# Depthwise convolution one image at a time with 384 columns a matmul, and GpSimd adding both E tiles of six pairs

### What is the reference?

```python
h = group_norm1(x, n1_g, n1_b)                       # over all channels and pixels of an image
f = dwconv(h, w3, b3) + dwconv(h, w5, b5) + dwconv(h, w7, b7)   # depthwise, same padding
g = sigmoid(conv1x1(f, gate_w, gate_b))
x = x + conv1x1(f * g, proj_w, proj_b)
h = group_norm1(x, n2_g, n2_b)
q, k, v = conv1x1(h, q_w, q_b), conv1x1(h, k_w, k_b), conv1x1(h, v_w, v_b)   # N = 9216 pixels
attn = softmax(q.T @ k * 64 ** -0.5)                  # per image, 9216 x 9216
return x + (attn @ v.T).T
```

### What does the change do?

It works on one image at a time: matmuls take the four windows of one image (4 x 96 = 384 columns) where they took the same window of two. The channel groups, not the windows, now lie on the four groups of partitions, so there are half as many convolution matmuls; edge rows are zeroed by VectorE (image 0) and GpSimd (image 1) after ScalarE scales channel by channel; the band matrices need 8 rows of weights instead of 40 and are a quarter in size. Image 0's convolution waits for its own norm alone. The 1x1 weights come transposed from the host. Pixels are permuted by window, the same for keys and queries. In attention, for pairs 12, 15, 18, 21, 31 and 34 of a block GpSimd adds both E tiles and VectorE none.

```diff
-COLS = 4
-CSET = 2 * COLS
-NSET = C // CSET
-BAND_ROWS = 3
+GROUPS, COLS = 4, 4
+NK = C // GROUPS
+NSET = NK // COLS
+WN = WINDOWS * W
+TAP_COLS = NK * KW
+BAND_ROWS = 4
 BAND_GROUPS = WROWS // BAND_ROWS
-TAP_COLS = C * KW
+BOTH = (12, 15, 18, 21, 31, 34)
...
@@ SyncE
+            load_rows(1)
...
-            for s in range(NSET):
-                put_convolved(s)
-                if s:
-                    sp.wait_ge(f_out[(s - 1) % 2], 64 * ((s - 1) // 2 + 1))
-                    get_convolved(0, s - 1)
+            for q in range(NSET):
+                put_convolved(0, q)
+                if q:
+                    written(q - 1)
+                    get_convolved(0, q - 1)
+            written(NSET - 1)
             get_convolved(0, NSET - 1)
+            for q in range(NSET):
+                put_convolved(1, q)
@@ GpSimd
+            for k in range(NSET):
+                for e, w in enumerate((0, WINDOWS - 1)):
+                    pool.wait_ge(rows_scaled, NK + COLS * (k + 1))
+                    at = xr[:, 1, COLS * k:COLS * k + COLS, w, PAD:PAD + W]
+                    nc.gpsimd.tensor_tensor(at, at, edges[:, e:e + 1].unsqueeze(2).to_broadcast([P, COLS, W]), ALU.mult
+                                            ).then_inc(xr_ready, 1)
...
                 pool.wait_ge(adda_free, NSLOT + NPAIR * n + p)
+                if p in BOTH:
+                    nc.gpsimd.tensor_tensor(accA[:, n % 2, :], accA[:, n % 2, :], E[:, slot_of(n % 2, p), 1, :], ALU.add
+                                            ).then_inc(both_added, 1)
+                    pool.wait_ge(both_added, len(BOTH) * n + BOTH.index(p) + 1)
                 nc.gpsimd.tensor_tensor(accA[:, n % 2, :], accA[:, n % 2, :], e, ALU.add).then_inc(adda_free, 1)
@@ ScalarE
+            def scale_rows(b, k):
+                at = xr[:, b, k, :, PAD:PAD + W]
+                nc.scalar.activation(at, at, ACT.Identity, bias=aff1[:, b, 1, k:k + 1], scale=aff1[:, b, 0, k:k + 1]
+                                     ).then_inc(rows_scaled, 1)
...
             for i in range(BAND_GROUPS):
                 take_bands(i)
-                if i == BAND_GROUPS - 3:
-                    root(0)
...
+            for b in range(B):
+                root(b)
+                act.wait_ge(aff_ready, b + 1)
+                for k in range(NK):
+                    scale_rows(b, k)
@@ VectorE
-                    if p + 1 < NPAIR:
+                    if p + 1 < NPAIR and p + 1 not in BOTH:
                         add_b(n, p + 1)
...
             joint_kernel()
+            dve.wait_ge(const_ready, 4)
+            row_masks()
             row_stats(0)
-            weight_norms()
-            row_stats(1)
-            for s in range(NSET):
-                take_convolved(s)
+            row_norm(0)
+            for k in range(NSET):
+                mask_rows(k)
+            row_stats(1)
+            take_convolved(0)
+            row_norm(1)
+            nc.vector.tensor_copy(ident16[:], ident[:]).then_inc(const_ready, 1)
+            weight_norms()
+            for s in range(1, 2 * NSET):
+                take_convolved(s)
@@ TensorE
+            for i in range(BAND_GROUPS):
+                for k in range(BAND_ROWS):
+                    for g in range(GROUPS):
+                        a = nc.tensor.matmul(ps[GRP * g:GRP * g + GRP, i, k * TAP_COLS:(k + 1) * TAP_COLS],
+                                             shifts[0:K_ROWS, BAND_ROWS * i + k, :], wsum[0:K_ROWS, g * TAP_COLS:(g + 1) * TAP_COLS],
+                                             start=True, stop=True, tile_position=(0, GRP * g))
+                a.then_inc(bands_ps, 1)
...
-                for k in (0, 1):
-                    for dx in range(KW):
-                        for g in range(WINDOWS):
-                            rows = slice(GRP * g, GRP * g + GRP)
-                            for h in range(COLS):
-                                c = CSET * s + COLS * k + h
-                                a = nc.tensor.matmul(
-                                    ps[GRP * h:GRP * h + WROWS, 4 * (s % 2) + g, k * B * W:(k + 1) * B * W].rearrange(
-                                        "p (b x) -> p b x", b=B),
-                                    bands[rows, c * KW + dx, :], xr[rows, :, c, dx:dx + W],
-                                    start=(dx == 0), stop=(dx == KW - 1), tile_position=(GRP * g, GRP * h))
+                for dx in range(KW):
+                    for g in range(GROUPS):
+                        rows = slice(GRP * g, GRP * g + GRP)
+                        for h in range(COLS):
+                            k = COLS * q + h
+                            a = nc.tensor.matmul(
+                                ps[GRP * h:GRP * h + WROWS, 4 * (s % 2) + g, 0:WN].rearrange("p (w x) -> p w x", x=W),
+                                bands[rows, k * KW + dx, :], xr[rows, b, k, :, dx:dx + W],
+                                start=(dx == 0), stop=(dx == KW - 1), tile_position=(GRP * g, GRP * h))
                 a.then_inc(conv_ps, 1)
...
+            convolve(0, 0)
+            convolve(0, 1)
+            pe.wait_ge(conv_out, 1)
+            stats(2, core, STAT1_BANK[1])
+            pe.wait_ge(var_ready, 2)
+            convolve(0, 2)
+            convolve(0, 3)
+            for q in range(NSET):
+                convolve(1, q)
+            pe.wait_ge(conv_out, 2 * NSET)
```

More of the change, by code:

```diff
@@ L163, in program @@
         x_ready = sem("x_ready")
-        xr_in = [[sem(f"xr_in{b}{q}") for q in range(QUARTERS)] for b in range(B)]
+        xr_in = [[sem(f"xr_in{b}{q}") for q in range(NSET)] for b in range(B)]
         cw_in = sem("cw_in")
@@ L168, in program @@
         shifts_ready = sem("shifts_ready")
-        w_zero = sem("w_zero")
+        rowp_in = sem("rowp_in")
+        rows_scaled = sem("rows_scaled")
         wsum_ready = sem("wsum_ready")
@@ L391, in _ @@
                     sp.wait_ge(v_ps, NCH * (b + 1))
-                    for s in range(NSET):
-                        get_convolved(b + 1, s)
+                    written(2 * NSET - 2)
+                    written(2 * NSET - 1)
+                    for q in range(NSET):
+                        get_convolved(b + 1, q)
                 with sp.Fori(1, NCH - 1) as ii:
@@ new lines, in _ @@
+            nc.gpsimd.affine_select(out=band, in_=band, compare_op=ALU.not_equal, fill=1.0, base=0,
+                                    pattern=[[-1, WROWS], [1, GRP]], channel_multiplier=-1).then_inc(pool_step, 1)
+            pool.wait_ge(pool_step, 3)
+            nc.gpsimd.affine_select(out=band, in_=band, compare_op=ALU.is_ge, fill=0.0, base=KW - 1,
+                                    pattern=[[0, WROWS], [0, GRP]], channel_multiplier=-1).then_inc(pool_step, 1)
+            pool.wait_ge(pool_step, 4)
@@ L415, in _ @@
[L415 to L423, removed]
@@ L662, in joint_kernel, with row_masks @@
-            def joint_kernel():
-                dve.wait_ge(cw_in, 32)
-                dve.wait_ge(w_zero, 1)
-                both = [slice(at, at + KW + 1) for at in (0, BETA_ROW)]
-                for r in both:
-                    last = nc.vector.tensor_tensor(wsum[r, :], wraw[r, 0, :], wraw[r, 1, :], ALU.add)
-                chain(last)
-                for r in both:
-                    last = nc.vector.tensor_tensor(wsum[r, :], wsum[r, :], wraw[r, 2, :], ALU.add)
-                chain(last)
-                for at in (0, BETA_ROW):
-                    r = slice(at, at + KW)
-                    last = nc.vector.tensor_tensor(wsum[r, :], wsum[r, :], wraw[r, 3, :], ALU.mult)
-                last.then_inc(wsum_ready, 1)
+            def row_masks():
+                chain(nc.vector.tensor_reduce(fold[:], ident[:].rearrange("p (g i) -> p i g", g=GROUPS), AX.X, ALU.add))
+                nc.vector.tensor_reduce(edges[:, 0:1], fold[:, 0:PAD], AX.X, ALU.add)
+                nc.vector.tensor_reduce(edges[:, 1:2], fold[:, WROWS + PAD:WIN], AX.X, ALU.add)
+                chain(nc.vector.tensor_reduce(edges[:, 2:3], fold[:, PAD:PAD + WROWS], AX.X, ALU.add))
+                chain(nc.vector.tensor_scalar(edges[:, 0:2], edges[:, 0:2], -1.0, 1.0, ALU.mult, ALU.add))
+                nc.vector.tensor_scalar(core[:], ones[:], edges[:, 2:3], None, ALU.mult).then_inc(core_ready, 1)
@@ L678, in weight_norms @@
+            def joint_kernel():
+                dve.wait_ge(cw_in, 16)
+                r = slice(0, K_ROWS)
+                chain(nc.vector.tensor_tensor(wsum[r, :], wraw[r, 0, :], wraw[r, 1, :], ALU.add))
+                nc.vector.tensor_tensor(wsum[r, :], wsum[r, :], wraw[r, 2, :], ALU.add).then_inc(wsum_ready, 1)
             def weight_norms():
-                dve.wait_ge(mat_in, 32)
+                dve.wait_ge(nat_in, 32)
                 dve.wait_ge(prm_in, 16)
                 for k in (0, 1):
-                    nc.vector.tensor_reduce(wstat[:, k:k + 1], wnat[:, WQ + k, :], AX.X, ALU.add,
```

(136 more changed lines are left out.)

155 lines of the change are left out of this document (63 added, 92 removed).

### Where does the old version spend its time?

How to read it: one execution, slowest core, us unless ns; L and a number is a source line. 1 busy time by engine, 2 the same in 40 slices (tenths; PEclk the granted TensorE clock), 3 DMA queues, 4 the chain that set the end, 5 groups by cost and what they waited for, 6 DMA issues and landing times.

```text
span 2980.6 us, 57612 instructions
## 1 busy us (share of the span) xinstructions
PE 2831.4 (95%) x21297; PEld 971.8 (33%) x21297; DVE 2506.4 (84%) x3038; ACT 2258.7 (76%) x2362; POOL 1767.1 (59%) x1436
## 2 busy tenths in 40 slices
PE   6657999999999999999998899999999999999998
PEld 3433333333333333333332333333333333333332
DVE  4137999999999999999956899999999999999984
ACT  5016788888888888888886678888888888888887
POOL 1013566666666666666665466666666666666666
PEclk9878999999999999999998999999999999999999
DMA  4222010000000000000001000000000000000000
GB/s 125 59 56 65 13 37 10 10 10 10 10 10 10 10 10 10 10 10 10 8 5 43 8 8 10 10 10 10 10 10 10 10 10 10 10 10 10 11 11 4
DMA packets 47715, 53.11 MB, mean 18 GB/s; under 512 B 19776, under 2 KB 45888, under 8 KB 46928
## 3 DMA queue, kind: packets, MB, share of 16 engines
q1 hardware_dynamic: 47440, 49.46, 6.9%
HBM read 21.12 MB, written 14.16 MB: 12 GB/s over the span
## 4 chain that ended last, share of the span: by engine, by line
PE 85%; DVE 8%; issue 4%; ACT 2%; DMA 0%; SPq 0%; POOL 0%; POOLq 0%; DVEq 0%; ACTq 0%
PE ps L921 37%; PE ps L912 31%; PE ps L928 11%; DVE mxp L734 4%; PE ps L1034 2%; PE ps L1011 1%; DVE arena L757 1%; DVE ps L747 1%; ACT arena L504 1%; PE ps L944 1%; DVE ps L750 0%; ACT rsum L521 0%; DVE bn L825 0%; DVE arena L835 0%; DVE x_max L826 0%
## 5 line engine op out<-in xcount | busy, mean ns | idle before, releaser
L440 POOL TENSOR_TENSOR arena<-arena 128x512 f32<-128x512 f32 x1224 | 1556.8, 1272 | 810.5 <-ACT arena L504 730.5
L734 DVE TENSOR_REDUCE mxp<-ps 128x1 f32<-128x1024 f32 x1296 | 1571.3, 1216 | 207.2 <-PE ps L928 206.1
L504 ACT ACTIVATE arena<-ps,bnd 128x1024 f32<-128x1024 f32 x1296 | 1373.0, 1110 | 415.6 <-PE ps L912 345.0
L921 PE MATMUL ps<-arena 128*64 128x512 f32 x5184 | 1268.4, 605 | 1.0 <-ACT pvb L514 1.0
L912 PE MATMUL ps<-arena 64*128 64x512 f16 x7776 | 1058.0, 378 | 11.5 <-ACT rsum L521 5.9
L750 DVE TENSOR_TENSOR ps<-ps,arena 128x512 f32<-128x512 f32 x1260 | 868.9, 690 | 74.8 <-ACT arena L504 74.8
L542 ACT ACTIVATE ps<-mseed 128x1024 f32<-128x1024 f32 x612 | 629.1, 1028 | 57.1 <-ACT arena L504 1.5
L928 PE MATMUL ps<-arena,QM 64*128 64x512 f16 x2592 | 501.4, 383 | 18.4 <-DVE mxp L734 10.2
L912 PEld LDWEIGHTS ps<-arena 64*128 64x128 f16 x7776 | 372.7, 94 | 440.6 <-issue 33.2
L921 PEld LDWEIGHTS ps<-arena 128*64 128x64 f32 x5184 | 311.0, 136 | 510.7 <-issue 354.8
L928 PEld LDWEIGHTS ps<-arena,QM 64*128 64x128 f16 x2592 | 125.2, 93 | 731.9 <-DVE mxp L734 625.2
(11 more groups left out here) (114 smaller groups left out, 761.0 us busy)
## 6 DMA issues: line engine op xcount, KB each, us to landing
arena<-arena SPq DMA_DIRECT2D x144, 64.0 KB, 2.0
arena<-in_x_rows SPq DMA_DIRECT2D x8, 816.0 KB, 10.2
xs<-in_x SPq DMA_DIRECT2D x4, 1152.0 KB, 14.4
f_scratch<-arena SPq DMA_DIRECT2D x32, 144.0 KB
f<-f_scratch SPq DMA_DIRECT2D x64, 72.0 KB
x_scratch<-arena SPq DMA_DIRECT2D x4, 1152.0 KB, 13.9
QM<-arena SPq DMA_DIRECT2D x72, 64.0 KB, 2.0
xst<-x_scratch SPq DMA_DIRECT2D x72, 64.0 KB, 2.2
```

The source lines that it names most:

```text
L440: nc.gpsimd.tensor_tensor(accA[:, n % 2, :], accA[:, n % 2, :], e, ALU.add).then_inc(adda_free, 1)
L504: nc.scalar.activation(flat(E[:, slot_of(n % 2, p), :, :]), flat(ps[:, S_BANK + 2 * buf:S_BANK + 2 * buf + 2, :]), ACT.Exp, scale=bnd[:, 6 ...
L734: nc.vector.reduce_max(flat(mxp[:])[:, v:v + 1], flat(ps[:, bank:bank + 2, :]), AX.X).then_inc(mx_free, 1)
L921: a = nc.tensor.matmul(ps[C * t:C * t + C, ACC_BANK, :], V[:, t, p, :], E[:, slot_of(par, p), t, :], start=(p == 0), stop=(p == NPAIR - 1) ...
```

### How fast was the old version?

| what | before |
|---|---|
| time, median of 3 | 2980.9 us (2976.38 to 2981.15) |
| profiled execution, its own time | 2982.3 us |
| its span | 2980.6 us |
| TensorE matmul (PE) busy | 2831.4 us, 95% |
| VectorE (DVE) busy | 2506.4 us, 84% |
| ScalarE (ACT) busy | 2258.7 us, 76% |
| GpSimd (POOL) busy | 1767.1 us, 59% |
| mean granted TensorE clock | 0.983 |
| first convolution matmul, last one's copy begins | 70.72 us, 178.36 us |
| first gate matmul | 197.30 us |
| bands copied by ScalarE (L574) | 8 x 3526 ns |
| norm statistics (L717), 16 instructions an image | begin at 13.24 us and at 50.73 us, 7.5 us each |
| rows scaled by ScalarE (L567) | 16 x 1028 ns (128 x 768 each) |
| result copied by VectorE (L727) | 8 x 1757 ns |
| add of an E tile, VectorE (L750) | 1260 x 690 ns |

### What happened to the run time?

Change in run time: -3.0%.

| | before | after |
|---|---|---|
| time, median of 4 | 2981.03 us | 2890.2 us (2889.58 to 2894.99) |
| ratio after to before | | 0.9702, 95% interval 0.9685 to 0.9719 |
| profiled execution: its time, its span | 2982.3, 2980.6 us | 2894.99, 2893.2 us |
| first convolution matmul | 70.72 us | 25.81 us |
| copy of the last convolution result begins | 178.36 us | 98.00 us |

(The block is the distance between VectorE's copies of its row sum, L757 before and L782 after.) The gate starts 97.5 us sooner, but the span is only 87.4 us shorter: all that lies behind the gate lost 10.1 us.

A forecast was written before the change was run, and what follows sets the result against it. The prediction took the stage before the first gate matmul as one serial path and TensorE as hardly waiting in attention. It summed 2980.9 - 86 (that stage) - 5 (attention) to about 2890 us, range 2868 to 2915 us.

The forecast's parts named there:

- The start of the convolution: Ahead of the first gate matmul: smaller bands, image 0's statistics; convolution starts near 29 us instead of 70.7, 42 us sooner.
- The convolution: Convolution matmuls: 1792 records limited by streamed columns, 40 ns each, issue gaps hidden; 72 us instead of 107.6, 33 us saved.
- The way back through DRAM: Before the gate: image 0 returns during image 1's convolution, so 19 us shrink to a copy of about 2, saving 16.
- The deduction for image 1's norm: In the convolution stage: a few us lost at image 1's norm, taken off the 33 us saved.
- The step that failed outright: Attention: 6 x 0.69 us off VectorE in a block can only win, about 5 us; GpSimd's adds fit its idle time.
- strongest way to the other side: Attention: 216 second adds of GpSimd, 1.27 us each, delay exponentials and TensorE in full, plus 275 us, near 3165; slower 0.03.

### Why the prediction's total was right and two of its steps were not

The forecast of 2890 us met the measured 2890.2 us because misses cancel. In the trace the part ahead of the gate, whose matmuls are the first behind the convolution, gained 97.5 us where 86 were forecast, and all that follows lost 10.1 us where 5 were to be won; the profiled execution is 4.8 us slower than the median, so the two don't add up to the median exactly.

The main cause is the stage ahead of the first gate matmul, which starts at 99.8 us where it started at 197.3. The prediction gave it three terms, 42, 33 and 16 us; they measured 44.9, 35.4 and 17.1. Its own figures for the middle one, 107.6 to 72 us, give 35.6 and not 33, and the three add up to 91 where it booked "about 86": the missing 5 us stand in it only as "a few" for image 1's norm.

- **The start of the convolution.** Forecast near 29 us, measured 25.8 us. The statistics of image 0 took 7.5 us as said but ended at 14.9 us, not near 19, which is the difference; from there to scale and bias it took 7.5 us (7 forecast), scaling and masking four channels 3.3 us (3 forecast), and the copies of the bands summed to 7.7 us (7 forecast). With the convolution made to wait for both norms again it starts at 45.1 us and the kernel takes 2909.25 us: 19.3 of the 44.9 us come from not waiting for image 1, 25.6 from the smaller preparation.
- **The convolution: the time met by luck.** The step said that bursts are limited by streamed columns, 20 ns for 192 and so 40 ns for 384, and that the stops between bursts would be hidden: 72 us. It took 72.2 us, but neither half holds. The 20 ns come from a count of the chain that leaves records out; a burst holds 128. At a granted clock of 1.00 (2.4 GHz) a burst runs at 18 ns a record of 192 columns and 28 ns a record of 384, so columns alone don't set it. Over the whole convolution, without the stops, it is (72.2 - 13.9) / 1792 = 32.5 ns, with a granted clock of 0.88 on average and the pause for image 1's norm in it. And the stops are not hidden: 13.9 us remain of 33.2.
- **What the width does.** With each matmul split in two of 192 columns and all else as changed, the convolution took 124.3 us and the kernel 2940.97 us: the width is worth 52 us. TensorE's stops go with the 16 KB packets of the DMA queue that the profile calls "instruction", one for every 128 matmuls with their weight loads. All 98 stops in eight traces end 1.2 to 1.8 us after such a packet is in. In the kernel before the packets start 3.71 us apart (median), and a burst of 128 lasts 2.3 us with 192 columns and 3.6 us with 384. Half as many instructions, each twice as wide, need half the packets and leave little to wait for. The split variant is 16.6 us slower than the convolution of before (107.6 us), which had 192 columns too: 8.2 us of that are more stops, 2.3 us the pause for image 1's norm, and the rest slower bursts at a granted clock of 0.81 against 0.87; what makes it so wasn't isolated, and the traffic beside the two differs little (65 and 59 GB/s).
- **The way back through DRAM.** Forecast to shrink from 19 us to about 2, measured 18.9 to 1.8 us. With image 0 fetched back only after the last store the gate waited 28.1 us and the kernel took 2910.31 us. What was missed is the price: with those fetches out of it the convolution took 60.4 us, where three traces with them have 68.4 to 72.2. Hiding them costs 8 to 12 us of stops and slower bursts, and the net gain against that variant is 14.5 us at the gate in the trace and 20.1 us in the kernel's time.
- **The deduction for image 1's norm.** A few us were taken off for it. It is one pause of 1.9 us (43.58 to 45.43 us), and lies within the 72.2 us.

**The step that failed outright is attention.** A block there is 512 queries against 36 pairs of key tiles; for each pair GpSimd adds the first exponential tile to its row sum and VectorE the second, and for six pairs the change gives both adds to GpSimd. The prediction said that this "can only win", about 5 us, since GpSimd's adds fit into its idle time. They fit into it inside the blocks, but each block grew from 72.34 to 72.57 us. Once a block, behind pair 30, VectorE has an output instruction (weighed V plus bias plus x), with two tensor inputs in SBUF. Without the add of pair 31 ahead of it, it starts 0.6 us sooner against the maxima matmuls beside it. It used to start 0.3 us ahead of GpSimd's adds and now starts 0.24 us behind the start of one, and then takes 1.31 us where it took 0.47. The lost 0.84 us exceed the 0.69 us of the add that was saved, and the maxima matmul behind it waits.

With pair 32 in place of 31, and as much work on GpSimd, the instruction took 0.48 us, the block 72.25 us and the kernel 2880.54 us; with all adds back on VectorE the kernel took 2881.91 us; with the attention part alone on the kernel before, 2993.44 us against 2983.79. So the attention part as it stands costs 8 to 10 us. Between the traces before and after its 10.1 us are 7.8 in the distances from block to block within the images, 0.8 between the images, and 1.6 at the end, less 0.1 ahead of the first copy. The end is a second, smaller miss: two of the six pairs, 31 and 34, come late in the block, and in the last one GpSimd is behind, so that TensorE waits 2.4 us for its row sum where it waited 1.1. Nor does a win of 5 us show without the meeting: with pair 32 the stretch from the gate to the end is 2784.3 us, with all adds on VectorE 2782.6.

The Trainium skill, "SBUF — State Buffer", section "Who interferes with whom", says that a VectorE instruction with two SBUF inputs contends with a GpSimd instruction that reads SBUF, that this is an exclusive lock, and that the order of issue decides which one is blocked. The traces agree. In the eight traces 183 output instructions start while a GpSimd add runs, 0.14 to 0.56 us behind its start, and every one of them ends 0.28 us after that add's end; the other 105 take 0.47 to 0.49 us. That page of the Trainium skill also says that an instruction with at most one SBUF input, outside the two-port modes, isn't affected. The add from PSUM and SBUF took 690 ns in both kernels, with 1767 us of GpSimd's work beside it and with 2043.

The prediction's strongest way to the other side, GpSimd's second adds delaying the exponentials in full for 275 us more, didn't occur: all idle time of ScalarE ahead of the exponentials is 414.2 us after and 415.6 before, and 1.1 us of it is put down to GpSimd's adds.

What stays open: the stops are tied to the instruction packets by their times alone, and no run changed that supply by itself. With the fetches beside the convolution some packets come late (the longest distance between two is 7.5 to 8.6 us in five traces, 6.4 in the one without them), but traffic doesn't settle it alone: there is a stop of 2.8 us at 22 GB/s, and a stretch of 13.6 us at 133 GB/s has none.

### What carries over to other kernels?

When work moves from one engine to another, look not only at the idle time of the receiver but at what each instruction behind the gap now starts beside: a VectorE instruction with two SBUF inputs can be worth placing just ahead of GpSimd's next SBUF read (0.47 us here, against 1.31 just behind its start). Look at the last block too, where the receiver's work ends the kernel. In a stage of thousands of small matmuls, halving their number at equal columns saved more than the streamed columns (124.3 to 72.2 us): find the bursts and stops in the chain of waits, and compare the length of a burst with the distance of the packets on the instruction queue. Transfers hidden behind such a stage aren't free (8 to 12 us here). And check a total that comes out right stage by stage: here a loss of 10 us hid in it.

### What did the runs show of the hardware that was not expected?

- Matmuls of 32 rows by 24 with sixteen tiles in turn, float32, in bursts of 128 records: at a granted clock of 1.00 (2.4 GHz), 28 ns a record of 384 columns and 18 ns a record of 192. At 0.50 (1.2 GHz) a record of 192 took 28 ns (3.61 us a burst in the kernel before), and at 0.54 one of 384 took 46 ns (5.85 us, in the variant that waits for both norms).
- TensorE's stops with no releaser end 1.2 to 1.8 us after a 16 KB packet on the DMA queue named "instruction", 98 of 98 in eight traces; there is one packet for 128 matmuls with their weight loads. In the kernel before they start 3.4 us apart or more.
- A VectorE instruction with two SBUF inputs that starts during a GpSimd add ends 0.28 us after that add, whatever its lead (183 of 183).
- Stops and DMA traffic go together in part only. The stretches of the changed kernel's convolution (start:end, length, TensorE busy and so on; the last three numbers are granted clock, DMA share and GB/s):

```profile
31.43:34.21 2.78, 0.01 (x1) 0.00 (x0) 2.08 (x6) 0.67 (x2) 0.00 (x0) 1.00 0.07 22
34.21:43.58 9.37, 9.37 (x300) 7.10 (x299) 8.24 (x16) 0.00 (x0) 0.00 (x0) 0.82 0.02 5
45.43:59.07 13.64, 13.64 (x463) 9.50 (x464) 5.50 (x16) 11.20 (x18) 3.21 (x5) 0.87 0.63 133
59.07:63.14 4.07, 0.00 (x1) 0.00 (x0) 1.66 (x1) 0.00 (x0) 3.52 (x5) 0.98 1.24 272
63.14:68.11 4.97, 4.97 (x128) 2.69 (x128) 0.00 (x0) 0.00 (x0) 0.00 (x0) 0.67 0.87 200
```

  Of the two stops shown the longer, 4.1 us, has the queues full at 272 GB/s, and 9.4 us almost without traffic have 300 records and no stop. But the stop at 31.43 us comes with 22 GB/s beside it, and 463 records run without one at 133 GB/s. The granted clock costs some of the rest: the burst of 128 at 63.14 us takes 4.97 us at 0.67, the one at 70.43 us 3.66 us at 1.00.
